# Rows of twelve groups turned by VectorE in 32x32 blocks and exchanged through DRAM in the MLP stages

**Trace summary.** The page is one execution under the profiler, slowest core; times in us unless marked ns, Lnnn a source line. Parts: engine busy times, 40 slices in busy tenths (PEclk is TensorE's granted clock), DMA queues, the critical chain, the costliest instruction groups (busy, mean ns, idle before and its releaser), DMA issues.

```text
span 251.7 us, 9862 instructions
## 1 busy us (share of the span) xinstructions
PE 239.5 (95%) x3727; PEld 181.3 (72%) x3727; DVE 162.6 (65%) x507; ACT 158.7 (63%) x396; POOL 154.1 (61%) x173
## 2 busy tenths in 40 slices
PE   5899889999999997999999999899999999999995
PEld 5776677787787774866777769576775766677775
DVE  7898888989989995454554543578888354442102
ACT  5469867767867749655444666887855666443340
POOL 4586847585685688577566677788774544554020
PEclk9999999999999999999999999999999999999999
DMA  6943433434355322411200000000000011110112
GB/s 189 327 139 84 126 133 108 128 102 130 105 176 169 105 64 86 131 55 67 83 0 0 0 0 0 4 4 0 3 4 0 3 42 42 42 32 11 44 42 83
DMA packets 17163, 18.01 MB, mean 72 GB/s; under 512 B 1648, under 2 KB 12656, under 8 KB 17136
## 3 DMA queue, kind: packets, MB, share of 16 engines
q1 hardware_dynamic: 16272, 15.41, 19.9%
q10 hardware_dynamic: 864, 2.24, 2.8%
HBM read 11.48 MB, written 4.59 MB: 64 GB/s over the span
## 4 chain that ended last, share of the span: by engine, by line
PE 80%; DVE 4%; POOL 4%; issue 3%; ACT 3%; DMA 2%; SPq 2%; POOLq 0%; ACTq 0%; DVEq 0%
PE bank L1278 23%; PE bank L1066 10%; PE pair L1066 10%; PE bank L1034 5%; PE bank L1144 4%; PE pair L1114 4%; PE bank L1126 3%; PE bank L1165 3%; PE pair L1291 3%; PE pair L1081 2%; PE bank L1073 2%; PE bank L1285 2%; PE bank L1316 2%; PE bank L1114 2%; PE bank L1094 2%
## 5 line engine op out<-in xcount | busy, mean ns | idle before, releaser
L818 ACT ACTIVATE xhat<-X,shift,rstd 128x128 f32 (+1 forms) x88 | 36.9, 485 | 40.9 <-POOL shift L340 40.9
L1278 PE MATMUL bank<-W,Kx 128*128 128x128 f32 x512 | 59.6, 275 | 0.0
L1278 PEld LDWEIGHTS bank<-W,Kx 128*128 128x128 f32 x512 | 58.5, 192 | 1.0 <-issue 1.0
L351 POOL TENSOR_TENSOR h<-hA,B 128x512 f32<-128x512 f32 x31 | 32.5, 1048 | 32.5 <-DVE hA L555 32.3
L555 DVE TENSOR_TENSOR hA<-bank,A 128x512 f32<-128x512 f32 x31 | 21.1, 681 | 32.8 <-PE bank L1034 17.6
L1066 PE MATMUL bank<-h,W 128*128 128x512 f32 x60 | 31.0, 597 | 1.4 <-ACT Kx L896 1.4
L338 POOL TENSOR_TENSOR rstd<-v_sb,minus_half 128x4 f32<-128x4 f32 x24 | 24.5, 1021 | 10.8 <-DVE v_sb L540 5.7
L1066 PE MATMUL pair<-h,W 128*128 128x512 f32 x62 | 29.4, 592 | 0.0
L359 POOL TENSOR_TENSOR Ss<-Sc,smax 128x512 f32<-128x512 f32 x16 | 16.8, 1050 | 18.0 <-DVE smax L581 17.9
L896 ACT ACTIVATE Kx<-bank,col 128x512 f32<-128x512 f32 x32 | 21.7, 677 | 8.1 <-PE bank L1066 8.1
L1034 PEld LDWEIGHTS bank<-ident,xhat 128*128 128x128 f32 x124 | 15.0, 142 | 14.8 <-issue 12.9
(11 more groups left out here) (157 smaller groups left out, 471.6 us busy)
## 6 DMA issues: line engine op xcount, KB each, us to landing
values_scratch<-Vs SPq DMA_DIRECT2D x8, 288.0 KB, 2.2
Vx<-values_scratch SPq DMA_DIRECT2D x32, 72.0 KB
gate<-gates_scratch SPq DMA_DIRECT2D x8, 256.0 KB
gate<-gates_scratch SPq DMA_DIRECT2D x4, 512.0 KB
out<-X SPq DMA_DIRECT2D x7, 256.0 KB, 2.3
Kx<-Ks SPq DMA_DIRECT2D x24, 64.0 KB, 2.3
X<-x SPq DMA_DIRECT2D x4, 256.0 KB, 5.9
W<-weights ACTq DMA_DIRECT2D x1, 640.5 KB, 3.7
```

Of the source, the lines that this page charges most:

```text
L351: pool.tensor_tensor(by_seq(h[:, p, :]), by_seq(hA[:, p, :]), B[:, seqs(gg)].unsqueeze(2).broadcast_to([P, GB, L]), ALU.add).then_inc(h_re ...
L818: last = act.activation(xhat[:, p, P * t:P * (t + 1)], X[:, x_tile(gg, t), :], ACT.Identity, bias=shift[:, p, t:t + 1], scale=rstd[:, p, t ...
L1278: last = pe.matmul(y[t // 2][:, P * t:P * (t + 1)], gT[:, p, n, P * t:P * (t + 1)], w(f"W2_{phase // 2}", n), start=(n == 0), stop=(n == N ...
```

**Starting point.**

- time, median of 3 runs: 254.29 us (254.21 to 255.05)
- span of the profiled execution: 251.7 us
- PE busy: 239.5 us (95%)
- DVE, ACT, POOL busy: 162.6, 158.7, 154.1 us
- chain that ended last: PE 80%, DVE 4%, POOL 4%

**Task.**

```python
# x: (128, 32, 128); scale and shift: per sequence, from the condition
# block 0, MLP half
h = layernorm(x, g2, be2)
h = h * (1.0 + scale_mlp) + shift_mlp
h = gelu(h @ W1 + b1) @ W2 + b2            # W1: 128x512, W2: 512x128
x = x + gate_mlp * h
# block 1, MLP half
h = film(rmsnorm(x, norm2_w), cond, film2_w, film2_b)   # x*(1+scale)+shift
h = gelu(h @ mlp_w1 + mlp_b1) @ mlp_w2 + mlp_b2
x = x + h
```

**Change tried.**

`rows_T` is no longer called in the MLP phases except in step 0, so groups 11 to 17 and 27 to 31 take another way. `apply` writes their `xhat` in another order of columns (block column j, tile t, feature s). VectorE's `transpose`, which turns 32x32 blocks, writes `xT`; SyncE stores `xT` to DRAM in one DMA and loads it in four DMAs into `hTs`; VectorE multiplies `hTs` by `A` in `modulate_turned`, one step later than `modulate` was (group g+1 in step g), and GpSimd's `add_shift` moves with it. The order of VectorE's step is now turn, statistics, modulation, aggregation, update.

```diff
@@ -66,6 +66,8 @@
 
         gates_d = nc.dram_tensor("gates_scratch", [TB, 2, NT, D], F32, kind="Internal").ap()
         values_d = nc.dram_tensor("values_scratch", [2, P, TG * OW], F32, kind="Internal").ap()
+
+        turned_d = nc.dram_tensor("turned_scratch", [2, TB, L, TB, P], F32, kind="Internal").ap()
 
         X = sb("X", [P, NT, D])
         gate = sb("gate", [P, 2, NT, D])
@@ -102,6 +104,7 @@
         max1, top1, bias1, den1, rden1 = (sb(n, [P, TG]) for n in ("max1", "top1", "bias1", "den1", "rden1"))
         ssq, squares = sb("ssq", [P, 2, TG]), sb("squares", [P, TG, D])
         eps1 = sb("eps1", [P, 1])
+        xT, hTs = sb("xT", [P, 2, GN]), sb("hTs", [P, 2, GN])
         wqk = sb("wqk", [D, D + 2])
         gT = Kx
 
@@ -132,6 +135,7 @@
         fold_ready, rows_ready = sem("fold_ready"), sem("rows_ready")
         wqk_ready, wqk_copied = sem("wqk_ready"), sem("wqk_copied")
 
+        t_stored, t_loaded = sem("t_stored"), sem("t_loaded")
         stats_done, mv_done, v_ready, rstd_ready = sem("stats_done"), sem("mv_done"), sem("v_ready"), sem("rstd_ready")
         pool_chain, dve_chain = sem("pool_chain"), sem("dve_chain")
         xhat_ready, hT_ready, hA_ready, h_ready = (
@@ -180,6 +184,10 @@
         def by_seq(ap):
             return ap.rearrange("p (b t) -> p b t", t=L)
 
+        def exchanged(gg, phase):
+
+            return gg - 11 if phase == 1 else gg - 20
+
         def over_keys(ap):
             return ap.unsqueeze(2).broadcast_to([P, TG, L])
 
@@ -192,9 +200,10 @@
 
             for g in range(first):
                 step(g, g % 2)
-            with eng.Fori(0, turns) as i:
-                step(i * 2 + first, first % 2)
-                step(i * 2 + first + 1, (first + 1) % 2)
+            if turns:
+                with eng.Fori(0, turns) as i:
+                    step(i * 2 + first, first % 2)
+                    step(i * 2 + first + 1, (first + 1) % 2)
             for g in range(first + 2 * turns, NG):
                 step(g, g % 2)
 
@@ -310,10 +319,29 @@
                     at, up0 = W_AT["Wqkv"][0], W_AT["W1_0"][0]
                     sp.dma_start(W[:, at:at + 2 * D], weights[:, up0:up0 + 2 * D]).then_inc(wup_in, 16)
             sp.wait_ge(pv_done, 2 * NG - 1)
-            for n in range(NG // 2):
+            for n in range(2):
                 spread_gates(1, n, NG // 2)
 
+            def exchange(gg, phase):
+
+                n, p = exchanged(gg, phase), gg % 2
+                sp.wait_ge(hT_ready, gg + 1)
+                wait(sp, t_loaded, 16 * TB * n)
+                sp.dma_start(turned_d[p].rearrange("i s j f -> (i s) (j f)"), xT[:, p, :]).then_inc(t_stored, 16)
+                sp.wait_ge(t_stored, 16 * (n + 1))
+                if n > 1:
+                    sp.wait_ge(hA_ready, gg - 1)
+                for j in range(TB):
+                    sp.dma_start(hTs[L * j:L * (j + 1), p, :].rearrange("s (i f) -> s i f", i=TB),
+                                 turned_d[p, :, :, j, :].rearrange("i s f -> s i f")).then_inc(t_loaded, 16)
+
+            for n in range(7):
+                exchange(NG + 3 + n, 1)
+                if n < 2:
+                    spread_gates(1, n + 2, NG // 2)
             for g in range(NG - 1):
+                if g < 5:
+                    exchange(3 * NG + 3 + g, 3)
                 sp.wait_ge(x_updated, 3 * NG + 2 + g)
                 sp.dma_start(ov[:, x_group(g), :], X[:, x_group(g), :]).then_inc(out_done, 16)
             for half in range(2):
@@ -476,8 +504,10 @@
                         pool.wait_ge(gates_in[0], 16 * NG)
                         add_gated(0, 7)
                         return
-                    if phase == 1 or known(g, 0, 6):
+                    if first:
                         add_shift(gg + 2, p, phase, g)
+                    elif not (isinstance(g, int) and g == 1) and (phase == 1 or g < NG - 1):
+                        add_shift(gg + 1, 1 - p, phase, g - 1)
                     if phase == 1:
                         power(gg + 3, 1 - p)
                     elif known(g, 0, 5):
@@ -486,15 +516,17 @@
                         if p == 1:
                             pool.wait_ge(gates_in[1], 8 * (g + 1))
                         add_gated(1, g - 1)
+                        if isinstance(g, int) and g == NG - 1:
+                            add_shift(gg + 2, p, phase, g)
                     else:
                         keep(phase, g, p)
                 return step
 
             group_steps(pool, attention0)
-            group_steps(pool, mlp(1))
+            group_steps(pool, mlp(1), first=2, turns=2)
             power1(2 * NG + 3, 1)
             group_steps(pool, attention1, first=2, turns=2)
-            group_steps(pool, mlp(3), turns=2)
+            group_steps(pool, mlp(3), turns=0)
 
 
         @block.vector
@@ -554,6 +586,22 @@
                 wait(dve, h_ready, gg - 1)
                 dve.tensor_tensor(by_seq(hA[:, p, :]), by_seq(hT_ps[:, :]),
                                   A[:, seqs(gg)].unsqueeze(2).broadcast_to([P, GB, L]), ALU.mult).then_inc(hA_ready, 1)
+
+            def turn_rows(gg, p, phase):
+
+                n = exchanged(gg, phase)
+                dve.wait_ge(xhat_ready, gg + 1)
+                wait(dve, t_stored, 16 * n)
+                dve.transpose(xT[:, p, :], xhat[:, p, :]).then_inc(hT_ready, 1)
+
+            def modulate_turned(gg, p, phase):
+
+                dve.wait_ge(t_loaded, 16 * TB * (exchanged(gg, phase) + 1))
+                wait(dve, h_ready, gg - 1)
+                dve.tensor_tensor(hA[:, p, :].rearrange("p (t i r) -> p i t r", t=TG, i=TB),
+                                  hTs[:, p, :].rearrange("p (i t r) -> p i t r", i=TB, t=TG),
+                                  A[:, seqs(gg)].rearrange("p (t i) -> p i t", i=TB).unsqueeze(3)
+                                  .broadcast_to([P, TB, TG, L]), ALU.mult).then_inc(hA_ready, 1)
 
             def update(phase, g, p):
 
@@ -750,21 +798,22 @@
                         dve.tensor_copy(wqk[:, :], bank[6][:, 0:D + 2])
                         dve.tensor_scalar(wvp[:, D:D + 1], bank[6][:, D:D + 1], SCALE1, None, ALU.mult).then_inc(wqk_copied, 1)
                         return
-                    if phase < 3 or known(g, 0, 5):
+                    if not first and (phase == 1 or g < 6):
+                        turn_rows(gg + 2, p, phase)
+                    if phase == 1 or g < 5:
                         row_stats(gg + 3)
+                        dve.wait_ge(stats_done, gg + 4 - skipped)
+                    if not (isinstance(g, int) and g < 2) and (phase == 1 or g < 7):
+                        modulate_turned(gg + 1, 1 - p, phase)
+                    if phase == 1 or g < 5:
+                        aggregate(gg + 3, 1 - p, False, skipped)
                     if first:
-                        dve.wait_ge(stats_done, gg + 4 - skipped)
-                        aggregate(gg + 3, 1 - p, False, skipped)
                         modulate(gg + 2, p)
-                    elif phase < 3 or known(g, 0, 5):
-                        modulate(gg + 2, p, gg + 3 - skipped)
-                        aggregate(gg + 3, 1 - p, False, skipped)
-                    elif g < 6:
-                        modulate(gg + 2, p)
-                    if first and phase == 3:
                         update(2, 7, 1)
-                    elif not first:
+                    else:
                         update(phase, g - 1, 1 - p)
+                    if phase == 1 and isinstance(g, int) and g == NG - 1:
+                        modulate_turned(gg + 2, p, phase)
                 return step
 
             def attention1(g, p):
@@ -783,9 +832,9 @@
                 update(2, g - 1, 1 - p)
 
             group_steps(dve, attention0)
-            group_steps(dve, mlp(1))
+            group_steps(dve, mlp(1), first=2, turns=2)
             group_steps(dve, attention1, first=2)
-            group_steps(dve, mlp(3), turns=2)
+            group_steps(dve, mlp(3), turns=0)
             dve.wait_ge(xg_ready, 3 * NG)
             for half in range(2):
                 dve.wait_ge(y_ready, 4 * NG + half)
@@ -806,7 +855,7 @@
             act.dma_start(W[:, mid:hi], weights[:, mid:hi]).then_inc(wrest_in, 16)
             act.dma_start(row[:, :, :], rows.unsqueeze(0).broadcast_to([P, len(R_NAMES), D])).then_inc(row_in, 16)
 
-            def apply(gg, p, tiles=range(TG)):
+            def apply(gg, p, tiles=range(TG), in_blocks=False):
 
                 if tiles[0] == 0:
                     act.wait_ge(rstd_ready, gg + 1)
@@ -815,7 +864,11 @@
                     else:
                         wait(act, hT_ready, gg - 1)
                 for t in tiles:
-                    last = act.activation(xhat[:, p, P * t:P * (t + 1)], X[:, x_tile(gg, t), :], ACT.Identity,
+                    to, from_ = xhat[:, p, P * t:P * (t + 1)], X[:, x_tile(gg, t), :]
+                    if in_blocks:
```

(7 more changed lines are left out.)

**Effect.** Run time went up by 2.2%.

The changed kernel takes 259.90 us (257.85 to 261.72, five runs) against 254.29 us before; the ratio is 1.0215, 95% interval 1.0183 to 1.0247. The span of its profiled execution is 256.0 us (251.7 before), which belongs to the fastest of the five runs.

The account below looks back on a forecast made before the run. TensorE set the time; after the change the 7.35 us loop through VectorE, GpSimd and ScalarE exceeds its 7.01 us step. Of 5.3 us saved, 2.2 us come back: 254.3 - 3.0 = 251.3 us, range 249.0 to 255.5.

Parts of the forecast that it names:

- the exchange comes to 6.5 us and fits into the 8.2 us between a turn's end and its modulate: Both MLP stages: store 2.2 us to landing, four loads issued in some 1.7 us, about 2.3 us to landing; all hidden.
- The 2.2 and 2.3 us to landing: In the exchange of turned rows: 2.2 us for the store to land, about 2.3 us for the loads.
- late loads: Exchange loads landing late: 0.7 us more in each of twelve loops, 8.05 us a step, about 258 us; slower 0.24.
- What TensorE gives back: Twelve groups' transposes leave TensorE in the MLP stages: at most 12 x 0.44 = 5.3 us, with a step of 7.01 us.
- The loop of 7.35 us with slack: Loop through VectorE, GpSimd and ScalarE: 7.35 us against TensorE's 7.01 us, with about 1 us of slack in each stage.
- a loss of 2.2 us: Over twelve steps the loop falls 4.1 us behind; slack hides about 1.9 us, so 2.2 us of 5.3 us come back.
- a modulate held up by GpSimd: Modulate, both operands in SBUF, waits for GpSimd: 0.7 us more in each of twelve loops, about 258 us; slower 0.24.

**Why the prediction was wrong.**

The forecast was 251.3 us, about 3 us faster (249.0 to 255.5); the kernel took 259.9 us, 5.6 us slower than before.

**The main cause.** In the first MLP stage the exchange (one store of turned rows to DRAM and four loads back) shares the DMA engines with the broadcast of the MLP gates, 512 KB pieces whose transfers have the outermost size 4 and run on about four of the sixteen engines for 5 us and more. A store of turned rows fills all sixteen for under a microsecond, but it landed only when the few engines with the piece had finished: 5.2, 7.2 and 7.4 us to landing in place of 2.0 us. Store, loads and the next store follow each other, so three of TensorE's steps took 8.5, 10.5 and 10.9 us in place of 7.45 us. From `up` of step 2 to the end of the first stage's steps the kernel before took 44.8 us and the changed one 159.56 - 108.05 = 51.5 us, 6.7 us more, while the second stage took 2.7 us less; the profiled spans differ by 4.3 us. With the pieces sent as four transfers of outermost size 32 each, and nothing else changed but the counts in the waits for them, the stores took 2.0 to 2.6 us and the kernel 250.71 us, 9.2 us less than the changed kernel. The same edit left the kernel before at 254.59 us, beside 254.59 us without it.

The Trainium skill, "DMA: Bandwidth & Descriptors", section "Why a DMA increments its semaphore by 16 and not by 1", says that a hardware-generated transfer goes on the largest number of engines, up to 16, that divides the slowest dimension of both of its patterns. By that rule a piece whose slowest dimension is 4 gets four engines, and one of 32 gets sixteen; the trace agrees, with mostly two to three tenths of the engines busy for the one and up to nine tenths for the other.

**The step that failed: that the exchange comes to 6.5 us and fits into the 8.2 us between a turn's end and its modulate.** The 2.2 and 2.3 us to landing were right for a transfer alone (2.0 us measured for both) but were taken for all twelve groups. Beside a gate piece the store alone took 7.2 us, and with its four loads, 10.6 us followed each other on SyncE's queue. The diff itself shows the pieces between the exchanges; and before the change SyncE issued its four pieces over 25.4 us, each when the one before had landed, some 8 us apiece:

```profile
93.47 25.39 SPq L279 DMA_DIRECT2D gate<-gates_scratch  x4
```

That long transfer cost nothing then, as nothing on the path waited for a DMA in that stage. The chance of about one in four for slower named late loads as a way to lose, with 0.7 us more in every one of twelve loops and "about 258 us". By the forecast's own terms that sum is 254.3 - 5.3 + 12 x (8.05 - 7.01) - 1.9 = 259.6 us; that it stands next to the measured 259.9 us is luck, as the loss came another way: 3.0 and 3.4 us in two steps and 1.1 us in one, by a store that landed late and not by slow loads, in one stage only.

**What TensorE gives back: right.** A step without transposes takes 7.01 us, as computed, in the whole of the second MLP stage. From the first `up` of that stage to the last `down` run the kernel before took 241.69 - 188.34 = 53.35 us and the changed one 245.98 - 195.33 = 50.65 us: 2.7 us less, of which five groups of transposes make 5 x 0.44 = 2.2 us; the other 0.5 us, which the forecast did not have, is in the stage's first long step, where the transposes had waited 0.29 us for `xhat`. With the exchange in the second stage alone the kernel took 251.68 us.

**The loop of 7.35 us with slack: right in kind, mis-sized.** With the gate pieces out of the way the turns in the middle of the first stage, a hardware loop on VectorE, are 7.5 to 7.6 us apart and TensorE waits 0.36 and 0.27 us; in its last six steps this stage gains 1.3 of 6 x 0.44 = 2.6 us. In the second stage of the changed kernel, written out without a loop, the last turns are 6.9 us apart (217.57, 224.49, 231.34), and nothing is lost. The forecast's 3.0 us gained is close to what the exchange gives without the collision, 3.9 us, but it spread a loss of 2.2 us over both stages, where the second lost nothing.

**A term that was missing: the clock.** In the longest step TensorE had stood idle for 3.2 us, and for a stretch afterwards its matmuls took twice as long (the lower level, 1.2 GHz in place of 2.4): one `up` took 4.98 us in place of 3.44 us, 1.5 us more. The granted clock of the whole run was 0.993 in the fastest of the five runs (257.85 us), 0.993 and 0.987 in those near 260 us, and 0.98 in the slowest (261.72 us). With the pieces in four transfers it was 1.0.

**Not the cause: the new waits on VectorE.** The profile ends 10.2 us of VectorE's idle time on the store of turned rows. With the turn free of that wait the kernel took 259.14 us: VectorE waited for its other inputs instead, 26.1 us in place of 18.7 us for the normalised rows and 9.9 us in place of 8.7 us for the loads. Nor is it the queue: with two gate pieces issued by ScalarE the kernel took 259.70 us; a store beside a piece still needed 6.3 us, and the last of four loads 7.7 us.

**The other way to lose, a modulate held up by GpSimd, did not come.** Each of the twelve took 0.65 to 0.69 us, and at eleven of them GpSimd stood idle, so the changed kernel hardly put it to the test. In the kernel with two pieces on ScalarE's queue one modulate began (136.20 us) while an add of GpSimd still ran, and took 0.93 us.

**What to carry to other kernels.**

Before a DMA round trip is put on a path, list every transfer that is in flight in that stretch, with how long it runs and on how many engines; a median to landing, taken where the engines are free, says nothing of it. A broadcast whose outermost size is small can be slow without harm until a transfer that the path needs meets it: look for a DMA line that stands at a few tenths for microseconds, split that transfer so that it fills all the engines (outermost size 32 in place of 4 here), and don't expect another queue to help. A wait that the profile names on the new path is to be followed one link further back before it is loosened.

**What the runs showed that was not expected.**

- A transfer of 256 KB on all engines did not get past one of 512 KB on a quarter of them, even from another queue. In the kernel with two pieces on ScalarE's queue the piece went out from ScalarE's queue at 132.62 us, the store from SyncE's at 135.14 us, and the store landed at 135.14 + 6.31 = 141.45 us, some 8.8 us after the piece went out; in the changed kernel, both on SyncE's queue, the same distance was 121.42 - 112.60 = 8.8 us. The Trainium skill, "DMA: Bandwidth & Descriptors", section "Queues, rings and completion order", says that an engine takes turns between its queues packet by packet, a packet being a chain of several descriptors. The trace shows no gain from turns here: the store landed no sooner for being on the other queue. Whether the last of its data or only the report of its landing had to wait, the runs don't show.
- A step costs VectorE's loop 0.7 us less where it is written out than in a hardware loop. In the kernel with the pieces in four transfers, steps 2 to 5 of the first MLP stage are a hardware loop on VectorE and GpSimd, and the turns are 7.5 to 7.6 us apart; step 6 is the same work written out, and from its turn (141.99 us) to the next (148.83 us) it is 6.84 us. In the loop 0.3 us of idle time stand before each modulate and up to 0.24 us before the first 128x4 operation behind the aggregation, and in step 6 neither does. No run changed the loop alone. In the second stage of the changed kernel, all written out, the last two distances are 6.9 us; the one before, 7.6 us, has a load with 3.8 us to landing in it, beside an output store that itself needed 4.0 us, and 0.75 us of waiting at the modulate.
